# A graph attention layer rewritten: weighted sums one group behind the logits, rows weighted in place, gather buffers returned in quarters

## The chip, the core and the metric

The kernel runs on one core of a Trainium2 chip. The metric is the device time of one execution in microseconds (us); the time of the kernel before is the median of three runs. Engine names are those of the profile: PE is TensorE's matmul, PEld its weight load, DVE is VectorE, ACT is ScalarE, POOL is GpSimd, SP is SyncE. L854 is line 854 of the kernel before.

## The reference

A graph with 6250 nodes of 256 values and 106250 edges (source, destination and, for the first two layers, a weight), sorted by destination. Two residual parts, each behind a layer norm and a ReLU:

```python
# part 1: two graph convolutions (g1, g2), each y = segment_sum(h[src] * weight, dst), then a projection
# part 2, first layer (g3): attention with 4 heads of 64 values
h = (x @ gat_W).reshape(n, 4, 64)
logits = leaky_relu(a_src[src] + a_dst[dst], 0.2)         # one per edge and head
alpha = segment_softmax(logits, dst)                      # exp(logits - max over the destination) / sum
x1 = prelu(segment_sum(h[src] * alpha, dst) + gat_bias)
# part 2, second layer (g4): one head, q, k, v from x1
out = segment_sum(v[src] * segment_softmax(q[dst] . k[src]), dst) + x1 @ Wskip + bskip
```

Everything is float32.

## The kernel before

The edges are cut into 52 groups (`NGW`) of 16 columns (`UW`) of 128 edges. For each group POOL issues 16 indirect DMAs, the gathers, of 128 source rows each into one of four buffers (`NBW`) of `G`. The destinations of a group lie in a window of 128 nodes (rarely more: `nwin` says how many, `xb` how many extra ones came before). A one-hot matrix per column says which edge goes to which node of the window; with it TensorE scatters (adds the edges' rows into PSUM) and, transposed, spreads a value of the window's nodes to its edges.

The program is a table build (`prepare`), two convolutions (`gcn_layer`, g1 and g2), the attention layer g3 (`softmax_layer(..., gat=True)`) and the last layer g4 (`transformer_layer`). Each engine has its own loop over the groups, written out in the order in which that engine is to work, and engines meet by semaphores alone. In g3 the loop has four bodies a pass (`passes`, L832): body k makes the logits of group k and, in the same body, the sums of group k-1.

One body of g3 before, engine by engine:

- DVE (L1059 on): loads of table values (5 a body); the node work of the window before (`node_gat`, 18 operations, L963 to L996); the mask copy (L1075); the logits L (L1078); an If for extra windows (L1035); leaky ReLU; two segmented scans F and W (L1108, L1109); the index copy; half of the next group's one-hots (L944); the scans over the window's nodes (L1119 to L1125), which wait for PE's transposes of W; another If (L1020); the other half of the one-hots; the maxima (L1134 to L1139); then, after ScalarE's exponential, the weights and maxima into a copy `Gp` of the rows (L1147 to L1150) and the 16 columns of rows times their weights, four instructions (L1154), each one quarter. Behind the fourth one increment gives the whole buffer back to POOL (L1159).
- PE (L1221 on): 16 score columns (L1230) and 16 add columns (L1249), two matmul instructions each; an If (L1255) after the first half; the transposes of W (L1277, L1278) for the scans, the node's transposes (L1197), the product with `wqk` (L1209, L1210), another If (L1320), the transposes of In and Out (L1337, L1338) and of the next one-hots (L1187).
- ACT: the node's exponential (L1360), an If (L1395), two copies out of PSUM for the node (L1366, L1370), the finished sums (L1378), the transposed one-hots (L1354), the exponential of the logits (L1423).
- POOL waits, before the first gather of group g, until group g-4 is weighted (`s_done`).

g4 is a layer of the newer kind already: its body adds a group's columns quarter by quarter, PE returns each quarter to POOL (L1851), the rows are not copied, and two window values come out of one table read (`load_pack`, L73). g1, g2 and g3 read each value by itself (`load_wide`, L105). No register can be used before its TENSOR_LOAD has come back.

Of the kernel before, what the change touches and what calls it, by code (L numbers as in the profile page):

```python
# [21 lines left out]
P = 128  # L22
# [497 lines left out]
def gcn_layer(nc, m, tag, layer):  # L520
# [7 lines left out]
    with ExitStack() as c:  # L528
# [33 lines left out]
        def _(sp):  # L562
# [28 lines left out]
            with sp.Fori(0, NGW) as k:  # L591
                d0, nwin, base, last = load_wide(nc, m, sp, k, ("d0", "nwin", "base", "last"))
# [10 lines left out]
        def _(dve):  # L603
# [50 lines left out]
            with dve.Fori(0, NGW) as k:  # L654
                nwin, base = load_wide(nc, m, dve, k, ("nwin", "base"))
# [21 lines left out]
        def _(pe):  # L677
# [31 lines left out]
            with pe.Fori(0, NGW // NBW) as t:  # L709
                for b in range(NBW):  # L710
                    nwin, base = load_wide(nc, m, pe, t * NBW + b, ("nwin", "base"))
# [22 lines left out]
        def _(act):  # L734
# [23 lines left out]
            with act.Fori(0, NGW) as k:  # L758
                nwin, base = load_wide(nc, m, act, k, ("nwin", "base"))
# [11 lines left out]
def softmax_layer(nc, m, tag, gat):  # L771

    HH = H if gat else 1
    RW_ = AGW if gat else RW
    SW = HC + 1 if gat else RW
    table = m.t3 if gat else m.t4
    LD = 16 if gat else 32
    ST = 32 if gat else 16
    KN = 16 if gat else 5
    KK = 12 if gat else 9  # L780
    NQ = UW // QW
    GL = UW * 16
    with ExitStack() as c:
# [3 lines left out]
        G = sb("G", [P, NBW, UW, RW_])  # L787
        oh, ohx, ohT = sb("oh", [P, 2, UW, P]), sb("ohx", [P, UW, P]), sb("ohT", [P, UW * P])
        relx, scol, stage = sb("relx", [P, UW]), sb("scol", [P, HH]), sb("stage", [P, RW_])
        relz = sb("relz", [P, UW])  # L790
        win, winx = sb("win", [P, 2, H if gat else RW]), sb("winx", [P, H if gat else RW])
        mkr = sb("mkr", [HH, 2, 3 * (P + 1)])
        L, F, W, M, W2 = (sb(n, [P, HH, UW]) for n in ("L", "F", "W", "M", "W2"))
        T = sb("T", [P, 2, HH, UW])
        z = sb("z", [P, HH, UW + 1])
        run, In, Lb, Out = sb("run", [HH, P + 1]), sb("In", [HH, P]), sb("Lb", [HH, P + 1]), sb("Out", [HH, P])
        if gat:
            mkx = sb("mkx", [P, 2, HH, UW])
            Gp = sb("Gp", [P, UW, AGW])
            rec = sb("rec", [P, AGW])  # L800
            v, v2, t4, lt, q = sb("v", [P, D]), sb("v2", [P, D]), sb("t4r", [P, RW]), sb("lt", [P, 2, P]), sb("q", [P, RW])
# [26 lines left out]
        uh = lambda t_: t_.rearrange("p h u -> p u h")  # L828
        flat = lambda t_: t_.rearrange("p h u -> p (h u)")
        cols = lambda t_, k: t_[:, bass.ds(k * UW, UW)]  # L830

        def passes(eng, body):  # L832

            body(0, 0, 0, 0, agg=False)
# [1266 lines left out]
```

## Time and profile before

| | |
|---|---|
| median of 3 runs (lowest, highest) | 6393.99 us (6369.94, 6403.17) |
| the profiled execution, its span | 6392.3 us, 6390.5 us |
| mean granted TensorE clock | 0.740 of full speed |
| busy: PE, DVE, ACT, POOL | 4026 us (63%), 2605 us (41%), 881 us (14%), 3249 us (51%) |
| bytes moved | 586 MB, 92 GB/s over the span |

The four layers follow one another: g1 from 168 to 1400 us of the span, g2 to 2797, g3 from 2798 to 4721, g4 from 4721 to the end. No engine is busy for the whole span, so the shares of the page say little; a layer is read from its own stretch, group by group. "Idle before" in a row is how long that engine sat still just before, and the arrow names what came last. "issue" and "remote" are names for idle time that ends at nothing the profile shows.

### The profile page before, as it was taken

What the parts mean: (1) busy time and instruction counts of PE and PEld (TensorE: products, weight loads), DVE (VectorE), ACT (ScalarE), POOL (GpSimd) and SP (SyncE); (2) the same over time, 40 slices, a digit from 0 to 9 for tenths busy, and PEclk for the clock granted to TensorE, in tenths of its full rate; (3) what the DMA queues carried; (4) which work ended last, traced back from release to release, by engine and by line L of the source; (5) the groups of instructions that cost most, each with busy time, mean ns of one, the idle gap of its engine ahead of it and who ended that gap; (6) DMA issues with size and microseconds to landing.
All of it is one profiled execution on the core that took longest, in us unless ns stands there. A gap on an engine that the chain in (4) does not pass through costs nothing. (4 is left out here: it accounts for less than half of the span.)

```text
span 6390.5 us, 79383 instructions
## 1 busy us (share of the span) xinstructions
PE 4026.4 (63%) x16038; PEld 3022.2 (47%) x16039; DVE 2605.2 (41%) x9965; ACT 881.0 (14%) x2343; POOL 3248.5 (51%) x3401
## 2 busy tenths in 40 slices
PE   1344444453666666645766666766757777877778
PEld 1233333342444444434555555555635555655566
DVE  8233333342333333324444444444434444444444
ACT  4000000000000000001011010101002222222222
POOL 2666666646666666634434444443333544554452
PEclk6677777775767676767677676677668888888888
DMA  5333333333333333322222222222222333333332
GB/s 150 116 110 111 112 111 109 112 90 106 111 114 111 113 111 114 109 66 71 77 68 75 74 71 77 69 77 71 67 60 70 90 86 86 91 91 86 86 88 59
DMA packets 323608, 586.18 MB, mean 92 GB/s; under 512 B 82891, under 2 KB 216070, under 8 KB 322950
## 3 DMA queue, kind: packets, MB, share of 16 engines
q0 software_dynamic: 159744, 440.25, 25.0%
q1 hardware_dynamic: 144153, 125.73, 6.4%
q10 hardware_dynamic: 19056, 12.87, 0.7%
q8 instruction: 239, 3.92, 0.3%
q14 instruction: 416, 3.41, 0.2%
HBM read 514.81 MB, written 63.78 MB: 91 GB/s over the span
## 5 line engine op out<-in xcount | busy, mean ns | idle before, releaser
L558 POOL DMA_INDIRECT g_G<-t,srcI x1664 | 1615.3, 971 | 868.8 <-issue 478.6
L854 POOL DMA_INDIRECT g_G<-t,srcI x832 | 801.1, 963 | 1003.3 <-DVEq L1159 764.1
L1509 POOL DMA_INDIRECT g_G<-t,srcI x832 | 790.5, 950 | 799.2 <-PE g_ps L1851 512.8
L725 PE MATMUL g_ps<-g_G,g_oh 128*128 128x256 f32 x3328 | 887.5, 426 | 11.3 <-DMA g_G<-t,srcI 5.7
L610 DVE TENSOR_SCALAR g_oh<-iota,g_relx,g_wx 128x128 f32<-128x128 f32 x1664 | 462.9, 357 | 1002.6 <-DMA in_endI<-ends_in 638.6
L1840 PE MATMUL g_psA<-g_win,g_ohT 128*128 128x257 f32 x1664 | 588.5, 446 | 375.7 <-issue 230.6
L725 PEld LDWEIGHTS g_ps<-g_G,g_oh 128*128 128x128 f32 x3328 | 725.8, 221 | 189.3 <-issue 58.5
L1590 DVE CUSTOM_DVE_ANT_0 g_junk<-g_G,g_psA 128x257 f32<-128x257 f32 x832 | 350.9, 422 | 850.4 <-PE g_psA L1840 478.4
L1249 PE MATMUL g_ps<-g_Gp,g_oh 128*128 128x264 f32 x1664 | 557.1, 497 | 31.3 <-issue 31.0
L682 PE MATMUL g_psT<-ident,g_a 128*128 128x128 f32 x106 | 41.8, 394 | 834.3 <-DVE g_a L617 605.8
L1840 PEld LDWEIGHTS g_psA<-g_win,g_ohT 128*128 128x128 f32 x1664 | 309.7, 214 | 472.7 <-issue 280.0
L1851 PE MATMUL g_ps<-g_G,g_oh 128*128 128x257 f32 x1664 | 528.3, 408 | 1.4 <-ACT g_stage L1959 1.4
L1249 PEld LDWEIGHTS g_ps<-g_Gp,g_oh 128*128 128x128 f32 x1664 | 408.4, 254 | 130.1 <-issue 37.6
L682 PEld LDWEIGHTS g_psT<-ident,g_a 128*128 128x128 f32 x106 | 17.7, 167 | 875.5 <-issue 875.5
L1851 PEld LDWEIGHTS g_ps<-g_G,g_oh 128*128 128x128 f32 x1664 | 338.8, 206 | 80.4 <-issue 25.6
L1230 PE MATMUL g_psA<-g_win,g_ohT 128*128 128x4 f32 x1664 | 326.7, 332 | 18.3 <-issue 10.2
L1230 PEld LDWEIGHTS g_psA<-g_win,g_ohT 128*128 128x128 f32 x1664 | 322.3, 301 | 18.1 <-issue 9.2
L944 DVE TENSOR_SCALAR g_oh<-iota,g_relx 128x128 f32<-128x128 f32 x832 | 177.6, 285 | 362.9 <-DMA g_G<-t,srcI 206.8
L1963 ACT ACTIVATE g_oh<-g_oh,g_p 128x128 f32<-128x128 f32 x832 | 253.9, 390 | 6.4
L1578 DVE TENSOR_SCALAR g_oh<-iota,g_relx 128x128 f32<-128x128 f32 x832 | 250.2, 303 | 0.0
L1154 DVE TENSOR_TENSOR g_Gp<-g_G,g_psP 128x1024 f32<-128x1024 f32 x208 | 238.7, 1201 | 0.0
L765 ACT ACTIVATE g_stage<-g_ps 128x256 f32<-128x256 f32 x104 | 40.0, 384 | 1375.2 <-DMA in_endI<-ends_in 1008.4
(289 smaller groups left out, 4657.2 us busy)
## 6 DMA issues: line engine op xcount, KB each, us to landing
g_G<-t,srcI POOLq DMA_INDIRECT x3328
g_own<-t SPq DMA_DIRECT2D x159, 128.0 KB
t<-g_t SPq DMA_DIRECT2D x53, 132.0 KB
g_rec<-t SPq DMA_DIRECT2D x53, 132.0 KB
g_rec<-h SPq DMA_DIRECT2D x53, 128.5 KB
x<-g_o SPq DMA_DIRECT2D x53, 128.5 KB
g_rec<-x SPq DMA_DIRECT2D x53, 128.5 KB
t<-g_t4r SPq DMA_DIRECT2D x53, 128.5 KB, 2.3
```

Of the source, the lines that this page charges most:

```text
L558: pool.indirect_dma_start(G[:, b, u, :], None, table, IOA(ap=m.srcI[:, g * UW + u:g * UW + u + 1], axis=0)).then_inc(s_g[b][u // QW], 16)
L610: nc.vector.tensor_scalar(oh[:, u, :], m.iota[:], relx[:, u:u + 1], wx[:, u:u + 1], ALU.is_equal, ALU.mult).then_inc(s_oh, 1)
L725: last = nc.tensor.matmul(ps[:, 0:D], oh[:, u, :], G[:, b, u, :], start=(u == 0), stop=(u == UW - 1))
L854: pool.indirect_dma_start(G[:, b, u, :], None, table, IOA(ap=m.srcI[:, g * UW + u:g * UW + u + 1], axis=0)).then_inc(s_g[b], 16)
L1230: last = nc.tensor.matmul(psA[:, u * H:u * H + H], ohT[:, u * P:u * P + P], win[:, b % 2, :], start=True, stop=True)
L1249: last = nc.tensor.matmul(ps[:, 0:RW_], lhs, rows_of(bp, u), start=(u == 0), stop=(u == UW - 1))
L1509: pool.indirect_dma_start(G[:, b, u, :], None, m.t4, IOA(ap=m.srcI[:, g * UW + u:g * UW + u + 1], axis=0)).then_inc(s_g[b][u // QW], 16)
L1578: return nc.vector.tensor_scalar(oh[:, b % 4, u, :], m.iota[:], relx[:, b % 2, u:u + 1], None, ALU.is_equal)
L1590: nc.vector.tensor_tensor_reduce(out=junk[:, u % 2, :], in0=G[:, b, u, :], in1=psA[:, u % 2, 0:RW], scale=1.0, scalar=0.0, op0=ALU.mult, o ...
L1840: nc.tensor.matmul(psA[:, u % 2, 0:RW], ohT[:, u, :], win[:, r, :], start=True, stop=True).then_inc(s_pa, 1)
L1851: last = nc.tensor.matmul(ps[:, 0:RW], oh[:, b2, u, :], G[:, b2, u, :], start=(u == 0), stop=(u == UW - 1))
L1963: last = nc.scalar.activation(src[:, u, :], src[:, u, :], ACT.Copy, scale=p[:, r, u:u + 1])
```

## The change

`gcn_layer` (g1, g2): on SP, DVE, PE and ACT the two table reads for the number of windows and the base become one packed read; the base is worked out from it by an addition.

`softmax_layer` becomes `gat_layer`, for g3 alone. Its main parts:

```diff
 # gcn_layer, each of four engines
-                nwin, base = load_wide(nc, m, dve, k, ("nwin", "base"))
+                nwin, past = load_pack(nc, m, dve, k)
+                base = past + k
 # POOL
                 if g >= NBW:
-                    pool.wait_ge(s_done, g - NBW + 1)
+                    pool.wait_ge(s_ok, g - NBW + 1)
                 for u in range(UW):
+                    if g >= NBW and u % QW == 0:
+                        pool.wait_ge(s_aq, (g - NBW) * NQ + u // QW + 1)
 # DVE, body k
+                    dve.wait_ge(s_exp, k)
+                    nc.vector.tensor_tensor(G[:, b1, :, ROW:AGW], uh(M[:]), <lastE of k-1>, ALU.mult).then_inc(s_lastM, 1)
+                    weigh(k - 1, b1, 0)
+                    weigh(k - 1, b1, 1)
...                     <scol>; <L of k, waits for all four quarters and s_pa>
+                    weigh(k - 1, b1, 2)
+                    logits_more(k, nwin, xb, xb1)          # the If for extra windows
...                     <leaky ReLU, F>
+                    weigh(k - 1, b1, 3)
...                     <W>
+                    node_maxima(n1)
...                     <run, Lb, In, Out, copy>
+                    one_hot(k + 1, b + 1, 0)
+                    node_factors(n1)
+                    one_hot(k + 1, b + 1, 1)
...                     <T, W2, M, z>
+                    node_rows(n1)
+                    one_hot(k + 1, b + 1, 2)
+                    node_prelu(n1)
+                    one_hot(k + 1, b + 1, 3)
+                    nc.vector.tensor_copy(relx[:, r], cols(m.relW, k + 2)).then_inc(s_relx, 1)
+                    aggregate_more(k - 1, nwin1, xb1, xb + nwin - 1 + xb1)      # an If
+            def weigh(k, b, q):                            # rows times p, in place in G, p in PSUM
+                nc.vector.tensor_tensor(rows, rows, <p of quarter q>, ALU.mult).then_inc(s_gp, 1)
 # PE, body k
+                    with pe.If(nwin1 < 2):
+                        pe.sem_inc(s_ok, 1)
+                    turn_hot(k, b, NQ - 1)
+                    nc.tensor.matmul(psF, m.ones[0:1, :], pf[:], start=True, stop=True).then_inc(s_pf, 1)
+                    score(k, kh, b, NQ - 1)
...                     <If for extra windows>
+                    for q in range(3):
+                        add(q)                             # each ends in s_aq + 1
...                     <transposes of W>
+                    add(3)
...                     <transposes of In, Out>
+                    turn_hot(k + 1, b + 1, 0)
+                    turn_hot(k + 1, b + 1, 1)
+                    score(k + 1, khn, b + 1, 0)
+                    turn_hot(k + 1, b + 1, 2)
+                    score(k + 1, khn, b + 1, 1)
+                    node_turn(n1)
+                    score(k + 1, khn, b + 1, 2)
+                    node_multiply(n1)
...                     <If for extra windows>
 # ACT
+                    nc.scalar.activation(mkx[:], <mask of k, once per head>, ACT.Copy).then_inc(s_mkx, 1)
+                    nc.scalar.activation(p, z[:, :, 0:UW], ACT.Exp)
+                    nc.scalar.activation(pf[:], z[0:1, :, UW], ACT.Exp)
+                    nc.scalar.activation(heads(G[:, b, :, 0:ROW])[:, :, :, HC], uh(z[:, :, 0:UW]), ACT.Exp).then_inc(s_exp, 1)
+                for h in range(H):                         # node_own: the window's own rows
+                    last = nc.scalar.activation(v2[:, h * HC:h * HC + HC], rec[:, h * SW:h * SW + HC], ACT.Copy, scale=e[:, 1, h:h + 1])
```

The copy `Gp` is gone: the weights, the maxima and the weighted rows are written into `G` itself. ACT's order in a body is: evict quad 3, If, mask copy, node exponential, evict quad 0, own rows, evict quad 1, the three exponentials, the finished sums, evict quad 2, the node's two copies, If. A body of g3 reads two packed values per engine where there were five reads. Chains of one shared counter become a semaphore for each step. The first and the last body stay outside the loop.

## Rows read from the trace of the kernel before

**Rows 1.** Busy by stretch: length, busy PE, PEld, DVE, ACT, POOL, clock, DMA.

```profile
2798.00:4721.00 1923.00, 1271.93 (x5312) 1020.65 (x5312) 894.02 (x3034) 198.55 (x472) 801.69 (x835) 0.69 0.26 71
4721.00:6390.00 1669.00, 1254.14 (x5477) 938.06 (x5477) 712.27 (x3543) 436.18 (x1250) 791.05 (x835) 0.86 0.31 85
```

**Rows 2.** Who waited for whom, g3: total us, times, longest.

```profile
POOL g_G L854 <- DVEq L1159: 764.1, 47, 30.8
```

**Rows 3.** Timeline of POOL in g3: start, length, instruction, [idle before, what ended it].

```profile
3703.59 0.95 POOL L854 DMA_INDIRECT g_G<-t,srcI  x1 [0.30 <-issue]
3718.68 0.95 POOL L854 DMA_INDIRECT g_G<-t,srcI  x1 [14.14 <-DVEq L1159]
```

**Rows 4.** Timeline of DVE in g3, same group.

```profile
3706.02 0.47 DVE L1119 TENSOR_TENSOR_SCAN g_run<-g_mkr,g_run,g_psR 4x128 f32<-4x128 f32 x1 [3.35 <-issue]
...
3708.28 1.66 DVE L944 TENSOR_SCALAR g_oh<-iota,g_relx 128x128 f32<-128x128 f32 x8 [0.64 <-DVE g_run L1125]
3711.49 0.29 DVE L1134 TENSOR_TENSOR g_T<-mkFL,g_psR 128x128 f32<-128x128 f32 x1 [1.56 <-PE g_psR L1338]
...
3713.67 4.59 DVE L1154 TENSOR_TENSOR g_Gp<-g_G,g_psP 128x1024 f32<-128x1024 f32 x4
```

**Rows 5.** Timeline of PE in g3, the same group.

```profile
3695.69 0.27 PE L1278 MATMUL g_psR<-ident,g_W 128*4 128x128 f32 x1
3695.80 0.38 PE L1197 MATMUL g_psN<-ident,g_t4r 128*128 128x128 f32 x2
```

**Rows 6.** Timeline of ACT in g3, the same group.

```profile
3707.43 0.38 ACT L1366 ACTIVATE g_lt<-g_psN 128x256 f32<-128x256 f32 x1 [19.52 <-remote]
```

**Rows 7.** Timeline of DVE late in g3, after the last gather.

```profile
4629.52 0.46 DVE L1119 TENSOR_TENSOR_SCAN g_run<-g_mkr,g_run,g_psR 4x128 f32<-4x128 f32 x1
...
4653.64 0.46 DVE L1119 TENSOR_TENSOR_SCAN g_run<-g_mkr,g_run,g_psR 4x128 f32<-4x128 f32 x1
```

**Rows 8.** Timeline of POOL, PE and ACT in g2, inside one run of gathers.

```profile
2050.11 1.00 POOL L558 DMA_INDIRECT g_G<-t,srcI  x1 [3.37 <-ACTq L766]
...
2056.64 0.42 PE L683 MATMUL g_psT<-ident,g_o 128*128 128x128 f32 x1
...
2057.18 0.38 ACT L739 ACTIVATE g_lt<-g_psT 128x256 f32<-128x256 f32 x1 [4.20 <-PE g_psT L683]
```

**Rows 9.** Timeline of POOL in g4: gathers that begin or end a run.

```profile
5519.19 0.95 POOL L1509 DMA_INDIRECT g_G<-t,srcI  x1 [10.54 <-PE g_ps L1851]
...
5540.78 0.94 POOL L1509 DMA_INDIRECT g_G<-t,srcI  x1 [0.30 <-issue]
5551.09 0.95 POOL L1509 DMA_INDIRECT g_G<-t,srcI  x1 [9.36 <-PE g_ps L1851]
```

**Rows 10.** Timeline of PE and DVE in g4 across the end of a body.

```profile
5543.55 0.42 DVE L1590 CUSTOM_DVE_ANT_0 g_junk<-g_G,g_psA 128x257 f32<-128x257 f32 x1 [9.39 <-remote]
5544.03 1.23 PE L1840 MATMUL g_psA<-g_win,g_ohT 128*128 128x257 f32 x2 [7.43 <-DVE g_L L1590]
```

**Rows 11.** Costliest groups of instructions in g3: count, busy us, mean ns, idle before.

```profile
L1249 PE MATMUL g_ps<-g_Gp,g_oh 128*128 128x264 f32 x1664 | 557.1, 497 | 31.3 <-issue 31.0
L1230 PE MATMUL g_psA<-g_win,g_ohT 128*128 128x4 f32 x1664 | 326.7, 332 | 18.3 <-issue 10.2 <-ACT g_ohT L1354 7.9
L1187 PE MATMUL g_psT<-ident,g_oh 128*128 128x128 f32 x832 | 175.3, 375 | 44.6 <-issue 37.8 <-DVE g_oh L944 6.6
L1354 ACT ACTIVATE g_ohT<-g_psT 128x512 f32<-128x512 f32 x208 | 122.4, 597 | 136.4 <-DMA g_G<-t,srcI 71.0 <-PE g_psT L1187 42.8 <-issue 18.4
```

**Rows 12.** Table reads of DVE by line 108 in g1: count, min/median/max ns.

```profile
L108 DVEq TENSOR_LOAD <-ctw x98: 299/303/700, 182.5 to 1378.0; - x98
```

**Rows 13.** Timeline of POOL in g1 at the start of a run.

```profile
731.37 0.95 POOL L558 DMA_INDIRECT g_G<-t,srcI  x1 [3.76 <-ACTq L766]
```

**Rows 14.** DMA queues by kind: packets, MB, share; g1 (first), g3 (second).

```profile
q14 instruction: 9, 0.07, 0.0%
q14 instruction: 183, 1.50, 0.3%
```

More of the change, by code:

```diff
@@ L837, in passes, with parts @@
                     body(t * NBW + j, t + j // NBW, t * 2 + j // 2, j % NBW)
-            for k in range((NGW - 1) // NBW * NBW + 1, NGW):
-                body(k, k // NBW, k // 2, k % NBW, lead=k < NGW - 1)
-            body(NGW, NGW // NBW, NGW // 2, NGW % NBW, logits=False, lead=False)
+            for k in range((NGW - 1) // NBW * NBW + 1, NGW + 1):
+                body(k, k // NBW, k // 2, k % NBW)
+        def parts(k):
+            if not isinstance(k, int):
+                return True, True, True
+            return k < NGW, k >= 1, k + 1 < NGW
         @block.gpsimd
@@ L931, in _ @@
         def _(dve):
-            yk, yn, yx = Tally(dve, s_chain), Tally(dve, s_node), Tally(dve, s_xch)
-            def one_hot(k, b, quads):
-                for qd in quads:
-                    if not (isinstance(k, int) and k < 2):
-                        dve.wait_ge(s_aq if gat else s_gp, (k - 2) * NQ + qd + 1)
-                        hold(m, dve)
-                    for u in range(qd * QW, qd * QW + QW):
-                        last = hot(b, u)
-                    last.then_inc(s_oh, 1)
@@ L943, in hot, with one_hot @@
-            def hot(b, u):
-                return nc.vector.tensor_scalar(oh[:, b % 2, u, :], m.iota[:], relx[:, u:u + 1], None, ALU.is_equal)
+            y = Tally(dve, s_node)
+            def one_hot(k, b, q):
+                if not (isinstance(k, int) and k < 2):
+                    dve.wait_ge(s_aq, (k - 2) * NQ + q + 1)
+                    hold(m, dve)
+                for u in range(q * QW, q * QW + QW):
+                    last = nc.vector.tensor_scalar(oh[:, b % 2, u, :], m.iota[:], relx[:, b % 2, u:u + 1], None, ALU.is_equal)
+                last.then_inc(s_oh, 1)
@@ new lines, in turn_hot, with score @@
+            def turn_hot(k, b, q):
+                pe.wait_ge(s_oh, k * NQ + q + 1)
+                if q >= 2 or not (isinstance(k, int) and k == 0):
+                    pe.wait_ge(s_oT, k * NQ + q - 1)
+                hold(m, pe)
+                turn_quad(oh[:, b % 2], q, s_T)
+            def score(k, kh, b, q):
+                if q == 0:
+                    pe.wait_ge(s_win[b % 2], kh * 16 + 16)
+                pe.wait_ge(s_oT, k * NQ + q + 1)
+                hold(m, pe)
+                for u in range(q * QW, q * QW + QW):
+                    last = nc.tensor.matmul(psA[:, u * H:u * H + H], ohT[:, u, :], win[:, b % 2, :], start=True, stop=True)
+                if q == NQ - 1:
+                    last.then_inc(s_pa, 1)
@@ L1427, in body @@
[L1427 to L1433 removed]
+                            finish(n1 + i)
+                            node_evict(n1 + i)
+                            node_result(n1 + i)
```

762 lines of the change are left out of this document (313 added, 449 removed).

## The prediction, made blind

> **What bounds the kernel now.** I read the busy shares first: no engine is full, so nothing follows from them alone, and the layers had to be read one by one. The stretches [rows 1] give g3 1923 us and g4, with as many groups and nearly the same PE work (1272 against 1254 us busy), 1669 us. g3 runs at a granted clock of 0.69, g4 at 0.86. The list of waits then shows g3's own limit: POOL sits still for 764.1 us until DVE gives a buffer back, 47 times, 16.3 us each [rows 2]. A gather takes 0.95 us and 0.30 to the next [rows 3], so 16 take 20.0 us, and a group's period in g3 is 20.0 + 16.3 = 36.3 us. The gathers set the floor, the chain between two runs of gathers sets the rest.
>
> That chain is read in the timelines of one group. The run of gathers ends at 3703.59 + 0.95 = 3704.54 [rows 3]. PE's transposes of W had run by 3695.96 [rows 5], yet DVE's scans, which need them, start at 3706.02 [rows 4], 10.1 us later; ScalarE's copy of the node's transposes starts 11.2 us after they ran [rows 5, 6]. Both are let go 1.5 to 2.9 us after the gathers end. Then everything runs in a row: scans, one-hots, maxima from 3711.49, weighting from 3713.67 to 3718.26, and POOL starts 0.42 us later [rows 3, 4]. Where no gathers run, late in g3, the same code takes 4653.64 - 4629.52 = 24.1 us a group [rows 7]. So in g3 half the chain is held up while POOL issues, and the other half holds up POOL.
>
> Gathers alone don't do this. In g2, 6.5 us into a run of them, ScalarE follows PE's transposes by 0.1 us [rows 8]. What differs is that g3's PE has passed an If shortly before (L1255, ahead of its second half of adds). g4 shows the same at its body's end, where the Ifs and the loop stand: DVE is still for 9.39 us and PE for 7.43, until 2.3 us after the run ends at 5541.72 [rows 9, 10]. I read it so: an engine that passes a branch while POOL issues gathers gets on again only about 2 us after the run.
>
> **The change part by part.** *Return by quarters.* Removed is the path exponential, copies, four weightings (4.59 us), return of the whole buffer. POOL now starts when PE has added the first quarter of group k-1. PE's busy time is 24.5 us a group [rows 1], of it scores 6.3, adds 10.7 and transposes of one-hots 3.4 [rows 11]. The order is packed as in g4, so I take g4's clock: 24.5 x 0.69 / 0.86 = 19.7 us. Call b the start of a run. Before b stand the last quarter of transposes and scores and the first quarter of adds, (6.3 + 10.7 + 3.4) / 4 x 0.8 = 4.1 us; 15.6 us remain. PE's If for extra windows stands directly ahead of the first add, when POOL is idle, so the transposes of W come out, in body order about 4 us into the run, with no branch of PE's behind them in that run. This is where the 10 us go. Next late is the end of the body: PE reaches its closing If at b + 15.6, within the run, which ends at b + 20.0, and gets on at b + 22.3 as in g4. There follow two packed reads (0.3 us each by DVE's row [rows 12]), the 4.1 us above, one eviction of 0.6 [rows 11], about 0.6 for branches and waits (my estimate; between the 0.1 of rows 8 and the 1.56 ahead of the maxima in rows 4) and 0.4 to POOL's start: 28.6 us a group.
>
> The other end for the period is g4's whole, 5551.09 - 5519.19 = 31.9 us [rows 9], which has in it what my chain leaves out (the loop's jump, DVE held at its own branch). DVE has more to do here than in g4, 17.2 us against 13.7 a group [rows 1]; three fewer reads (0.9 us) and three dropped copies take it to about 16. I take 31.0, near g4's row. Saving: 47 x (36.3 - 31.0) = 249 us.
>
> *Edits I cost at nothing.* ScalarE gets seven more small instructions a group (two exponentials, the mask, four own rows). Bounds are 0 and 0.6 us each, nearest rows 0.38 and 0.6 [rows 6, 11]; I take 0.3, so 2.1 us. It is busy 3.8 us a group [rows 1] and hidden by its idle time. The mask copy stands before the scan F; were it late by one eviction, 47 x 0.6 = 28 us come back. POOL's five waits instead of one: behind them only gathers are queued, which are needed three bodies later, so the wait by itself holds up no engine; a wait costs 0 to 0.4 us by the return in rows 3 and 4, I take 0. The added semaphore waits on DVE and SP's later window load lie beside DVE's spare 15 us a group; one microsecond on the chain would be 47 us. The first filling of four buffers stays, and the last three groups keep their 24 us: 0, between -15 and +15.
>
> *Packed reads in g1 and g2.* One read fewer, 0.30 us [rows 12], against one or two register operations, in 104 groups. If all of it stood on the chain between two runs (POOL idles 3.76 us there [rows 13]) it were worth 31 us; it may cost 10. Most reads fall inside a run, so I take -10.
>
> Sum, against the profiled execution: 6392.3 - 249 - 10 = 6133, say 6135 us. The span leaves 1.8 us outside it, and the median of the runs is 1.7 above that execution, so no correction is needed.
>
> The branch is also where the Trainium skill speaks (Runtime: NRT & Kernel Launch, section Instruction fetch mechanics): a taken branch whose target is outside the two loaded pages must fetch the page by DMA before it goes on. The trace agrees that g3 fetches, 183 instruction packets on one queue against 9 in g1 [rows 14], but not that this is long by itself: with the gathers gone the same branches fit in 24.1 us [rows 7]. By that rule alone, a loop of four bodies that stays outside the pages keeps its stall, and rival A below has less chance than the tail suggests.
>
> **The rivals.**
> A. *No hold-up left.* If the closing Ifs fell after the run, the period would be that of the tail, 24.1 us, or PE's 19.7 plus waits. For: rows 7, and g2's prompt answer [rows 8]. Against: 15.6 us of PE work is shorter than a run of 20.0, and g4 still stalls. Price 47 x 12.2 = 573 us: about 5810 us. Chance 0.08.
> B. *The hold-up moves into the middle: slower.* DVE's If for extra windows stands between weightings 2 and 3, some 1 to 2 us after b, and the weighting of the last quarter, scan W and with it PE's transposes are behind it. If DVE, or what it releases on PE, is held there until the run ends, the chain from the scans on begins at b + 20 + 1.5 as now, and is longer than now: after the maxima come half the one-hots (eight columns, 1.66), about seven node operations (0.3 each between L1134 and L1119, 2.1), two reads 0.6, one weighting 1.15, its add 2.5 and 0.4, together 8.4, where now 4.59 + 0.42 = 5.0 stand [rows 4, 12]. That is +3.4 us a group: 36.3 + 3.4 = 39.7, 6392 + 47 x 3.4 - 10 = 6542 us. It decides at the If: if the transposes of W reach DVE within 8 us of b, it doesn't happen. For: g4's DVE stalls at a branch [rows 10]. Against: in g3 now DVE passes the same If in the run and W reaches PE before 3695.7, 9 us before the run's end [rows 5]. Where only the third quarter waits, POOL stops after 12 gathers and lets DVE go early, and the period ends near today's: 6340 to 6425. Chance 0.23: 0.13 at the full price or close to it, 0.10 near today's time.
> C. *DVE sets the period.* With 16 us of work, its waits for its own results and one stall, 33.5 to 35.5 us: 6250 to 6345. Chance 0.09.
>
> **How the numbers follow.** The forecast has 0.60, with periods of 28.6 to 33.3 us, so 6020 to 6240. Faster by over 0.5% (below 6362; half a percent is about what a measurement of this kernel can tell from no change) is the forecast, A and C, 0.77; of B's milder half 0.09 lies within 0.5%, and slower is 0.14. The range of 5940 to 6385 takes in the forecast, C and the milder B up to no change, and leaves out most of A and the full B, 2 in 10. The likeliest case's own range is 6020 to 6240.
>
> **What would show it.** In the changed profile g3's stretch should be near 1923 - 249 = 1675 us, POOL's wait there 47 x 11 = 517 us and ended by PE's adds; its clock should rise from 0.69 towards 0.86. The scans over the window's nodes should start well inside a run of gathers, 5 to 8 us after it begins, and ScalarE's copy of the node's transposes should not wait for the run's end by 10 us. PE's longest gap should stand at its closing Ifs and end about 2 us after the run. g1 and g2 should keep their length within 30 us together. It is wrong if the scans again start 1.5 us after a run (rival B), if runs follow each other with gaps under 5 us (A), or if g3 shortens as told but g4, g1 or g2 change by more than 30 us.

## The result and the profile after

The kernel after takes 6666.32 us (median of 8 runs, 6655.99 to 6685.22), the kernel before on the same chip 6394.63. The ratio is 1.043, with a 95% interval of 1.0413 to 1.0447: 4.3% slower, where 6135 us, faster, was forecast.

A layer is compared by POOL's first gather of one group to that of the next, as a mean over groups 4 to 51, worked out from POOL's records:

| us a group | g1 | g2 | g3 | g4 |
|---|---|---|---|---|
| before | 23.81 | 24.53 | 36.25 | 30.84 |
| after | 23.90 | 24.39 | 40.73 | 31.64 |

So g3, which was to fall to 31.0 us, rose to 40.73. From its first gather to its last it took 1803.3 us before (2798.8 to 4602.1) and 2032.6 after: +229. g4, whose code is the same, took 1588.5 before and 1623.6 after: +35. These two are the loss.

Two parts of the page: the queues that carry instructions (packets, MB, share), and in the list of the costliest groups the gathers of g3 (count, busy us, mean ns, idle us before them and what ended most of it):

```profile
q14 instruction: 406, 3.33, 0.2%
q8 instruction: 147, 2.41, 0.2%
...
L844 POOL DMA_INDIRECT g_G<-t,srcI x832 | 792.6, 953 | 1241.2 <-PE g_ps L1186 977.0
```

The stretches of g3 and g4 (length, busy PE, PEld, DVE, ACT, POOL, clock, DMA share, GB/s), which answer to [rows 1]:

```profile
2793.00:4950.00 2157.00, 1304.26 (x5312) 1035.92 (x5312) 793.41 (x2879) 274.85 (x840) 793.67 (x837) 0.62 0.23 63
4950.00:6662.00 1712.00, 1258.59 (x5477) 942.39 (x5477) 709.39 (x3543) 437.50 (x1250) 791.01 (x832) 0.85 0.30 82
```

POOL's wait at the start of a group went from 764.1 us [rows 2] to 977.0. By 47 groups that is 16.3 to 20.8, and 20.0 + 20.8 = 40.8 is the new period: a group's loss is in that one wait, which TensorE's adds end. No engine has so much more work: VectorE has 100 us less, TensorE 32 more at a lower clock (0.62 for 0.69), ScalarE 76 more and is busy 275 of 2157 us. TensorE is busy 1304 of 2157 us. It isn't full; it is late. Nor are more instructions fetched: 406 + 147 packets over the span, where the page of before has 416 + 239.

One group shows where. POOL's timeline: the run's first and last gather, and the first of the next run.

```profile
3379.34 0.95 POOL L844 DMA_INDIRECT g_G<-t,srcI  x1 [21.56 <-PE g_ps L1186]
...
3398.15 0.94 POOL L844 DMA_INDIRECT g_G<-t,srcI  x1 [0.30 <-issue]
...
3418.16 0.95 POOL L844 DMA_INDIRECT g_G<-t,srcI  x1 [19.07 <-PE g_ps L1186]
```

VectorE's timeline over the same group:

```profile
3382.59 0.47 DVE L1063 TENSOR_TENSOR_SCAN g_run<-g_mkr,g_run,g_psR 4x128 f32<-4x128 f32 x1 [3.43 <-PE g_psR L1223]
...
3389.53 0.29 DVE L1087 TENSOR_TENSOR g_T<-mkFL,g_psR 128x128 f32<-128x128 f32 x1 [2.92 <-remote]
...
3390.91 0.16 DVE L1101 TENSOR_TENSOR g_z<-g_psR,g_M 128x4 f32<-128x4 f32 x1
3398.18 0.87 DVE L962 SCALAR_TENSOR_TENSOR g_v<-g_stage,g_e,g_v 128x64 f32<-128x64 f32 x4 [7.11 <-issue]
```

The scans start at 3382.59, 3.25 us into the run, and the whole softmax of the window is done by 3391.1, where [rows 4] has the scans 1.5 us behind the run. That half of the change works. Now TensorE and ScalarE:

```profile
3382.06 0.27 PE L1222 MATMUL g_psR<-ident,g_W 128*4 128x128 f32 x1
...
3385.12 0.65 PE L1132 MATMUL g_psT<-ident,g_oh 128*128 128x128 f32 x4
3386.76 0.63 PE L1132 MATMUL g_psT<-ident,g_oh 128*128 128x128 f32 x4 [0.98 <-DVE g_oh L915]
3397.18 1.84 PE L1148 MATMUL g_psA<-g_win,g_ohT 128*128 128x4 f32 x8 [9.80 <-issue]
3400.88 1.08 PE L1132 MATMUL g_psT<-ident,g_oh 128*128 128x128 f32 x4 [1.85 <-issue]
...
3413.51 6.81 PE L1186 MATMUL g_ps<-g_G,g_oh 128*128 128x264 f32 x16
```

```profile
3396.49 0.60 ACT L1273 ACTIVATE g_ohT<-g_psT 128x512 f32<-128x512 f32 x1 [17.00 <-DMA g_xin<-x_in]
3396.98 1.05 ACT L1285 ACTIVATE g_v<-g_rec,g_e 128x64 f32<-128x64 f32 x4
3402.17 0.60 ACT L1273 ACTIVATE g_ohT<-g_psT 128x512 f32<-128x512 f32 x1 [4.13 <-PE g_psT L1132]
3402.66 0.22 ACT L1335 ACTIVATE g_psP<-g_z 128x64 f32<-128x64 f32 x1
```

The one-hot transposes stand in TensorE's records at 3385.12 and 3386.76. ScalarE, idle for 17.00 us, copies the first at 3396.49, 11 us after its record, and the second at 3402.17, 3 us after the run. The label "DMA g_xin" on that idle time names another releaser, but what the copy waits for in the code is TensorE's increment; the second copy's label says so, and the trace has that semaphore's updates at 3396.37 and 3402.05, 0.1 us ahead of the two copies. Then the scores, the second half's transposes and the first quarter's adds follow one another until 3418. The increments come late in the same way as those of the transposes of W did before [rows 5, 6], but they are others, and behind them stands nearly all of TensorE's work for a group. The list of waits of g3 says the same over all groups (total us, times, longest):

```profile
POOL g_G L844 <- PE g_ps L1186: 935.7, 45, 25.9
ACT g_ohT L1273 <- DMA g_xin<-x_in: 846.1, 66, 22.7
...
PE g_psA L1148 <- issue: 514.9, 48, 15.0
```

In this run of gathers TensorE passes no branch; its branch records nearest to it stand at 3373.22 and 3406.01. That is what the prediction hadn't seen, and the experiments begin there.

### The profile page after: what moved, and what is told of

It reads as the page before. It is cut to its first block and busy times, and to the rows that moved or that the text cites. A ratio compares the mean times of both kernels' runs of the same rounds, so it can differ in the third digit from the quotient of the medians.

```text
span 6660.2 us, 78020 instructions
## 1 busy us (share of the span) xinstructions
PE 4068.8 (61%) x16038; PEld 3045.2 (46%) x16039; DVE 2499.0 (38%) x9810; ACT 958.6 (14%) x2711; POOL 3253.9 (49%) x3401
## 3 DMA queue, kind: packets, MB, share of 16 engines
q0 software_dynamic: 159744, 440.25, 24.1%
## 5 line engine op out<-in xcount | busy, mean ns | idle before, releaser
L558 POOL DMA_INDIRECT g_G<-t,srcI x1664 | 1628.9, 979 | 853.4 <-issue 478.6
L844 POOL DMA_INDIRECT g_G<-t,srcI x832 | 792.6, 953 | 1241.2 <-PE g_ps L1186 977.0
L729 PEld LDWEIGHTS g_ps<-g_G,g_oh 128*128 128x128 f32 x3328 | 730.0, 222 | 191.4 <-issue 58.5
L1148 PE MATMUL g_psA<-g_win,g_ohT 128*128 128x4 f32 x1664 | 371.1, 346 | 671.9 <-issue 543.7
L1148 PEld LDWEIGHTS g_psA<-g_win,g_ohT 128*128 128x128 f32 x1664 | 372.5, 329 | 696.8 <-issue 696.8
L1763 PEld LDWEIGHTS g_psA<-g_win,g_ohT 128*128 128x128 f32 x1664 | 309.6, 214 | 526.7 <-issue 355.9
L1186 PE MATMUL g_ps<-g_G,g_oh 128*128 128x264 f32 x1664 | 524.8, 477 | 0.0
L1186 PEld LDWEIGHTS g_ps<-g_G,g_oh 128*128 128x128 f32 x1664 | 389.1, 242 | 87.7
L1774 PEld LDWEIGHTS g_ps<-g_G,g_oh 128*128 128x128 f32 x1664 | 341.0, 208 | 81.4 <-issue 25.6
L1273 ACT ACTIVATE g_ohT<-g_psT 128x512 f32<-128x512 f32 x208 | 123.5, 594 | 1243.2 <-DMA g_xin<-x_in 942.1
L1132 PE MATMUL g_psT<-ident,g_oh 128*128 128x128 f32 x832 | 181.8, 358 | 148.2 <-DVE g_oh L915 93.2
L1501 DVE TENSOR_SCALAR g_oh<-iota,g_relx 128x128 f32<-128x128 f32 x832 | 253.4, 306 | 2.1 <-issue 2.0
L1012 DVE TENSOR_TENSOR g_G<-g_G,g_psP 128x1024 f32<-128x1024 f32 x208 | 246.9, 1208 | 0.0
```

The source lines that it names most:

```text
L558: pool.indirect_dma_start(G[:, b, u, :], None, table, IOA(ap=m.srcI[:, g * UW + u:g * UW + u + 1], axis=0)).then_inc(s_g[b][u // QW], 16)
L729: last = nc.tensor.matmul(ps[:, 0:D], oh[:, u, :], G[:, b, u, :], start=(u == 0), stop=(u == UW - 1))
L844: pool.indirect_dma_start(G[:, b, u, :], None, m.t3, IOA(ap=m.srcI[:, g * UW + u:g * UW + u + 1], axis=0)).then_inc(s_g[b][u // QW], 16)
L1148: last = nc.tensor.matmul(psA[:, u * H:u * H + H], ohT[:, u, :], win[:, b % 2, :], start=True, stop=True)
L1186: last = nc.tensor.matmul(ps[:, 0:AGW], oh[:, b1 % 2, u, :], G[:, b1, u, :], start=(u == 0), stop=(u == UW - 1))
L1501: return nc.vector.tensor_scalar(oh[:, b % 4, u, :], m.iota[:], relx[:, b % 2, u:u + 1], None, ALU.is_equal)
```

## The experiments

Letters in the expectations name the theories of the experiments, as each puts them, not the rivals of the prediction. Ratios are to the kernel before, run beside each, with 95% intervals; periods are those of g3 unless said. The experiments ran on several chips, where the kernel before takes 6344 to 6395 us and its own period is 36.06 or 36.25 (two profiles), so periods of different runs are compared to some 0.2 us and no closer.

**The branches.** The edit, in the new attention layer alone: each group's number of windows is a constant, so that TensorE, VectorE and ScalarE have neither the Ifs nor the packed reads. No window of this data has an extra part, so nothing else is left out.

```diff
-                nwin, xb = load_pack(nc, m, pe, k)
+                nwin, xb = 1, 0
-                    with pe.If(nwin1 < 2):
-                        pe.sem_inc(s_ok, 1)
+                    pe.sem_inc(s_ok, 1)
-                    with pe.If(nwin > 1):
...
```

> The new attention layer with the number of windows taken as 1 and the extra ones as 0 on TensorE, VectorE and ScalarE, so that their table reads and all their Ifs in that layer are gone (no window of this data has an extra part, so nothing else changes). Theory A, instructions in short supply: when POOL issues a run of gathers, TensorE has a limited store of instructions and gets new ones slowly, with or without a branch. Then the third layer's period stays at 38 to 41 us and the time at 6580 to 6670 us. Theory B, branches: TensorE is late because it passed its Ifs shortly before the run. Then the period falls to 29 to 33 us and the time to 6230 to 6330 us. Theory C, order alone: ScalarE's exponentials stand behind two evictions and the chain is long by itself; then this run changes nothing, 6620 to 6670.

Measured: 6567.33 us, 1.034 (1.0322 to 1.0359), period 39.55. The gathers' row on its page:

```profile
L844 POOL DMA_INDIRECT g_G<-t,srcI x832 | 791.5, 951 | 1185.2 <-PE g_ps L1166 923.5
```

The wait for the adds is 923.5 us for 977.0. All the Ifs and reads of the bodies are worth some 1.2 us a group of 40.7. The loop's own jump stays, once in four bodies: TensorE's branch records are now 161 us apart (3325.07, 3486.07), and the groups take 39.4 to 39.8 us in each of the four places. So the reading on which the forecast was built, that TensorE is late because it passed a branch, falls for the new layer. In the kernel before the jump does seem to cost something: the group right behind it takes 41.7 us in the mean, the other three of four 34.2 to 34.5.

**Gathers spread, with the new layer.** Quarters 1 to 3 of a group's gathers each wait for one more of TensorE's increments as well (the transposes of In and Out, the node's transposes, the node's product), so that a run never has sixteen in a row.

```diff
+                        if u // QW == 1:
+                            pool.wait_ge(s_bt, g - NBW + 2)
+                        if u // QW == 2:
+                            pool.wait_ge(s_turn, g - NBW + 1)
+                        if u // QW == 3:
+                            pool.wait_ge(s_prod, g - NBW + 1)
```

> The new kernel with POOL's second, third and fourth quarter of each group also waiting for TensorE's transposes of In and Out, for the node's transposes and for the node's product of the same body, so that a run of 16 gathers becomes four runs of 4 with gaps. Theory A (short supply in a long run): the lateness of TensorE's increments goes, the period is 29 to 34 us although POOL is given more waits, and the time 6200 to 6400 us. Theory B (branches): no branch is moved, the period stays at 40 us or grows by the waits, 6650 to 6750 us. Theory C (order alone): POOL only waits longer, 6650 to 6800 us.

Measured: 5980.91 us, 0.943 (0.941 to 0.945), period 28.11, better than either end expected. Its waits:

```profile
POOL g_G L850 <- PE g_psN L1162: 177.4, 47, 4.1
POOL g_G L850 <- PE g_ps L1192: 143.4, 46, 5.3
POOL g_G L850 <- PE g_psR L1236: 89.1, 46, 2.3
```

POOL now waits three times a group, 409.9 us in all over 47 groups, or 8.7 each, where it waited 20.8 at once. With POOL waiting more often the kernel is 9.6% faster than with the change as it stood (0.943 / 1.043).

**Gaps that are tied to nothing.** The added waits of the last experiment could have ordered something by accident. So instead POOL fills a tile of its own, 3000 values in 2.59 us, ahead of quarters 1, 2 and 3, in the new layer and in the old one.

```diff
 # new layer (the old one has: if g >= NBW and u % QW == 0 and u)
+                        if u:
+                            if slept:
+                                pool.wait_ge(s_idle, slept)
+                            nc.gpsimd.memset(idle[:], 0.0).then_inc(s_idle, 1)
+                            slept += 1
```

> The new kernel with POOL clearing 3000 values of a spare tile (some 2.5 us each by the 5.4 us of the 6400 values in the table build) ahead of the second, third and fourth quarter of each group in the third layer: the run of 16 gathers is cut into four of 4 with gaps that are tied to nothing. Theory A (a long run of gathers starves TensorE, a gap restores it): the period falls from 40 us to 29 to 34, the time to 0.95 to 0.99 of the kernel before. Theory D (it was the tying to TensorE's progress that helped, since gathers then miss its critical stage): no better than the new kernel, or worse by the 7.5 us a group, 1.04 to 1.10 of the kernel before.

> The kernel before with the same three clearings of 3000 values between the quarters of each group's gathers in its third layer. Theory A: the scans and ScalarE's copy come in the run instead of behind it, the run grows by 7.5 us to 27.5, the chain behind it shrinks from 16 us to some 5 to 9: period 33 to 36.5 us, 0.975 to 1.00 of the kernel before. Theory D, or branches as the cause: the chain still waits for the run's end, period 43 to 44 us, 1.05 to 1.06 of the kernel before.

Measured: the new layer 6190.14 us, 0.9757 (0.9728 to 0.9786), period 32.10; the old one 5959.74, 0.9386 (0.9356 to 0.9416), period 28.54. Work that nobody needs, three pieces of 2.6 us on POOL in every group, takes 6% off the kernel before. POOL's timeline in the old layer with gaps:

```profile
3401.21 1.16 POOL L861 DMA_INDIRECT g_G<-t,srcI  x1 [0.30 <-issue]
3402.36 2.59 POOL L859 MEMSET g_idle<- 1x3000 f32 x1
3405.11 0.95 POOL L861 DMA_INDIRECT g_G<-t,srcI  x1 [0.16 <-issue]
```

A gap lengthens the step from gather to gather from 1.25 to 3.9 us (3402.36 stands right behind the gather's 1.16); from first to last gather a run takes 26.4 us for 19.0, about 2.5 us more for each gap, so sixteen gathers with three gaps take 20.0 + 3 x 2.5 = 27.5 us. The period of 28.54 is almost that: POOL has become the limit, and of the 16.3 us a group of waiting of [rows 2] 1 us is left (277.1 us idle before gathers in the layer, 229.5 of it POOL's own issue).

**Fewer gathers.** The new layer issues 4 instead of 16 gathers for each group from the fifth on; the rows of the other 12 columns are left out, and every other engine does its whole work.

```diff
+                    if g >= NBW and u % QW:
+                        continue
-                        dve.wait_ge(s_g[b][q], kq * GL + GL)
+                        dve.wait_ge(s_g[b][q], kq * 16 + GL)
```

> The new kernel with 4 instead of 16 gathers for each group from the fifth on in the third layer (the first column of every quarter; the other columns keep old rows): what the new order takes beside a run of 5 us. Theory A: period 23 to 27 us, 0.88 to 0.92 of the kernel before. Theory C (the chain is long by itself, whatever POOL does): 33 us or more, 0.97 or more.

Measured: 5994.83 us, 0.9446 (0.9417 to 0.9475), period 28.11 (27.3 to 27.7 in three of four groups, 30.0 in the one over the loop's jump). So the new order of work needs 28.1 us beside runs of four, and 12.6 of the 40.7 come with the run of sixteen; beside no gathers at all it was not timed. The old order with no gathers needs 24.1 [rows 7]; 23 to 27 was expected of the new one, a little too low. The stretches of g3 with gathers spread and with a quarter of them:

```profile
2761.00:4306.00 1545.00, 1231.47 (x5312) 984.44 (x5312) 782.92 (x2879) 288.44 (x840) 788.88 (x834) 0.67 0.34 88
2766.00:4312.00 1546.00, 1236.08 (x5312) 990.41 (x5312) 780.94 (x2879) 288.46 (x840) 242.71 (x259) 0.67 0.14 37
```

With the gathers spread the core's DMA moves 88 GB/s in this stretch, with a quarter of them 37, and the layer takes the same time. So it isn't the amount of data that costs the 12.6 us, but that the gathers stand in a row. Whether POOL's issuing or the transfers of such a run do it, no run tells apart.

**The packed reads alone**, in g1 and g2 of the kernel before, beside the kernel before run as one of the experiments to have its layers:

```diff
-                nwin, base = load_wide(nc, m, dve, k, ("nwin", "base"))
+                nwin, past = load_pack(nc, m, dve, k)
+                base = past + k
```

> The kernel before with only the packed table reads of the two convolutions. All theories: the first two layers keep their length within 10 us, 6375 to 6405 us. If the last layer, whose code is the same in both kernels, grows by some 30 us here as it does in the changed kernel, then the place of its code in the program matters and not the new layer.

> The kernel before, unchanged, for its layers' lengths on the chip of these runs. All theories: 1.00; the place where the packed reads gained 0.5% must show against it: in the first two layers, or in the last one, whose code is the same.

Measured: 6324.21 us, 0.9954 (0.9936 to 0.9972), and 6347.4, 1.0002 (0.9984 to 1.0019). g1 is at 23.64 us a group for 23.58, g2 at 23.91 for 24.46. But g2 is at 24.05 too in the old layer with gaps, which has no packed reads, and at 24.39 in the kernel after, which has them. Half a microsecond a group in g2 comes and goes with edits elsewhere, so these 22 us can't be put down to the reads. On another chip the three forms at the end of this section, which have them, are at 23.87 to 23.88 and 24.41 to 24.48, and the form with short gaps next, which has not, at 23.84 and 24.47: there the reads move nothing.

**How much of a gap is needed.** The old layer with short gaps, 1000 values in 0.92 us, three a group; the same gaps in g1 and g2 instead; long gaps in g4 instead.

```diff
+        idle = sb("idle", [1, 1000])   # g4: 3000
+                    if g >= NBW and u and u % 4 == 0:
+                        nc.gpsimd.memset(idle[:], 0.0).then_inc(s_idle, 1)
```

> The kernel before with three clearings of 1000 values (0.9 us each) between the quarters of each group's gathers in its third layer, instead of 3000 values (2.6 us measured) that gave a period of 28.5 us with POOL never waiting. If a gap restores TensorE's supply fully however short, POOL stays the bound and the period is 20.0 + 2.6 + some 1 to 2, 23 to 25 us, 0.905 to 0.925 of the kernel before. If the supply needs the time, the lateness is back in part: 30 to 34 us, 0.955 to 0.985.

> The kernel before with three clearings of 1000 values between the quarters of each group's gathers in the two convolutions (periods 23.6 and 24.5 us, of which POOL issues 20.0 and waits 3.5). Theory A (the wait there is TensorE's lateness as well): the wait goes, the run is 22.7 us, period 22.8 to 23.5, 0.99 to 0.997 of the kernel before. Otherwise the gap comes on top: 26 us, 1.03.

> The kernel before with three clearings of 3000 values between the quarters of each group's gathers in the last layer, where gathers already come as 4, 4 and 8 (period 30.4 us). Theory A: the lateness that goes with the run of 8 falls away, 27.5 to 29 us, 0.975 to 0.99 of the kernel before. Branches as the cause of the stall at the body's end there: 30.5 to 33 us, 1.00 to 1.02.

Measured, in that order: 6200.68 us, 0.9699 (0.9683 to 0.9716), period 32.25; 6358.32, 0.9942 (0.9925 to 0.9958), g1 at 23.78 and g2 at 23.99; 6400.47, 1.0012 (1.0001 to 1.0022), g4 at 30.71. Short gaps give back 4.0 us (36.25 to 32.25) where long ones gave 7.5 (36.06 to 28.54): a break in the run is not enough, its length counts. In g1 and g2 the gaps did not come on top of the period, which would have been 26 us: POOL's idle time other than its own issue, over both layers, fell from 868.8 - 478.6 = 390.2 us to 608.7 - 444.2 = 164.5, nearly what the fills take (266.7). So the waits there shrink with gaps too, but little is gained (that g2's 0.5 us is the gaps' doing is no surer than above). g4 gains nothing, against what the theory of the runs expected. Its stretch, and VectorE's one-hots in it, which take 303 ns each in the kernel before:

```profile
4737.00:6399.00 1662.00, 1284.68 (x5477) 939.09 (x5477) 911.35 (x3543) 431.60 (x1250) 1164.47 (x979) 0.88 0.32 85
...
L1585 DVE TENSOR_SCALAR g_oh<-iota,g_relx 128x128 f32<-128x128 f32 x832 | 474.5, 639 | 0.0
```

TensorE is busy 1285 of 1662 us at a clock of 0.88, close to before [rows 1]. POOL's idle time before gathers and fills is 317.4 + 109.2 us for 799.2, less by what the fills take (373.5). But the fills cost VectorE time: the same 3543 instructions take 911 us for 712. So this run doesn't show that g4 is free of the runs; the gaps may have given back what the fills took from VectorE and POOL. What limits g4 stays open.

**More instructions for TensorE.** In g1 of the kernel before, twenty semaphore increments a group more on TensorE, at a place where it waits for VectorE anyway.

```diff
+                        for j in range(20 if layer == 1 else 0):
+                            hold(m, pe)
```

> The kernel before with 20 more instructions on TensorE per group in the first convolution (increments of a semaphore that nobody waits for), at a place where TensorE waits 11 us for VectorE anyway. Theory A1, TensorE has some 50 instructions at hand when a run of gathers begins and gets more only slowly: the 20 are paid at some 0.4 to 0.7 us each, the period grows from 23.6 to 29 to 37 us, 1.04 to 1.11 of the kernel before. Theory A2, TensorE runs on time and only its increments are delivered late after some microseconds of a run: the 20 are hidden, 23.6 to 24.5 us, 1.00 to 1.008.

Measured: 6437.72 us, 1.0068 (1.0046 to 1.009), g1 at 23.94 for 23.8. The growth that A1 expected of the period did not come: the increments fell into idle time, and the time is the one that A2 expected. Most of the 43 us more are not in g1 (1225.3 us from first to last gather for 1218.4) but in g4, whose code is the same (1622.3 for 1588.5). But the records show how TensorE's sequencer gets on in a run of g1. The semaphore instructions of one helper line, within 40 us of this run and within g3 of the kernel after (duration in ns: least, median, most):

```profile
L98 PEldq EVENT_SEMAPHORE  x34: 5/51/736, 699.7 to 737.4; - x34
...
L98 PEldq EVENT_SEMAPHORE  x791: 51/51/15487, 2901.1 to 4797.1; - x198
```

In the kernel before the six of TensorE in this window all take 51 ns. Here the run of gathers goes from 711.30 to 731.6. A first dozen of increments follow the loop's jump at 0.15 us each; from 724.2 on, inside the run, nearly each takes 0.7 us and comes 0.7 to 1.4 us behind the last, until 732.8, 1.2 us after the run. Over groups 4 to 51 of this g1, 330 of 1847 records of TensorE's sequencer take 0.65 to 0.8 us, all but six of them within a run or 3 us behind it. Nothing makes an increment wait, so what is late here is the instruction itself. In g3 of the kernel after none of 1835 such records takes 0.65 to 0.8 us; there the trace shows the increments of matmuls late, not the sequencer slow. That both have one cause isn't shown.

**ScalarE's order.** In the kernel after, ScalarE's own rows and the exponentials stand behind the copies of the first two one-hot quarters, and so wait for them [the timeline above, 3402.66]. The edit moves them ahead.

```diff
-                if lead:
-                    evict(ohT, 0, (k + 1) * NQ, s_T, s_oT)
...
-                if lead:
-                    evict(ohT, 1, (k + 1) * NQ, s_T, s_oT)
...
+                if lead:
+                    evict(ohT, 0, (k + 1) * NQ, s_T, s_oT)
+                    evict(ohT, 1, (k + 1) * NQ, s_T, s_oT)
```

> The new kernel with one edit on ScalarE: the window's own rows and the three exponentials stand ahead of the evictions of quads 0 and 1 instead of between and behind them, the run of 16 gathers unbroken. If the order on ScalarE cost the new layer its 4.6 us a group (exponentials 23.3 us after the run's start although their input is there after 11 to 15), the period falls from 40.8 to 34 to 37 us, 0.98 to 1.01 of the kernel before. If TensorE's lateness alone sets it (its own score columns wait for the same evictions), 39 to 41 us, 1.03 to 1.045.

Measured: 6679.87 us, 1.0481 (1.045 to 1.0511), period 40.95. The gathers' row:

```profile
L844 POOL DMA_INDIRECT g_G<-t,srcI x832 | 795.0, 956 | 1249.6 <-PE g_ps L1186 985.1
```

The wait is 985.1 us, as long as before the edit. In one group the exponentials now come 14.8 us into the run (3403.36, a run from 3388.61), where they came 23.3 us into it, and the period is what it was. So ScalarE's order is not what holds the group.

**The best form.** The kernel before with the packed reads and gaps of three shapes: three of 2000 values, seven of 1000 (one every two columns), three of 3000.

```diff
+        idle = sb("idle", [1, 2000])   # then 1000, 3000
+                    if g >= NBW and u and u % 4 == 0:   # 1000: u % 2 == 0
```

> The kernel before with the packed reads in the convolutions and three clearings of 2000 values (1.7 us each by the 2.6 us of 3000) between the quarters of each group's gathers in the third layer. If the supply needs about 2 us of gap to be full, POOL is the bound: 20.0 + 5.2 and 1 to 2 us, 25.5 to 27.5 us, 0.915 to 0.93. If it grows with the gap's length, between the 32.3 us of 0.9 us gaps and the 28.5 of 2.6: 29.5 to 31.5, 0.945 to 0.96.

> The same with seven clearings of 1000 values, one ahead of every second column: 6 us of gaps in all, each only 0.9 us. If the total of the gaps counts, 27 to 29 us, 0.925 to 0.94; if one gap has to be long to help, 31 to 34 us, 0.955 to 0.985.

> The same with three clearings of 3000 values, that is the earlier run with gaps of 2.6 us and the packed reads: 28.5 us as there, and the packed reads' own 0.3 to 0.5%: 0.932 to 0.938 of the kernel before.

Measured: 5965.53 us, 0.9345 (0.9316 to 0.9375), period 27.53; 5946.16, 0.932 (0.9295 to 0.9345), period 27.15; 5982.34, 0.9381 (0.9357 to 0.9404), period 28.15. With [rows 1] at 1923 us, g3 of the best is:

```profile
2798.00:4288.00 1490.00, 1133.08 (x5312) 938.22 (x5312) 945.74 (x3034) 197.99 (x472) 1107.32 (x1173) 0.76 0.35 92
```

```profile
L866 POOL DMA_INDIRECT g_G<-t,srcI x832 | 797.1, 958 | 276.6 <-issue 202.3
```

POOL's idle time other than its own issue is 74.3 us for the whole layer, where [rows 2] has 764.1 in one row, and TensorE's clock rose from 0.69 to 0.76. The gaps of a group add up to 2.8 us (three short: period 32.25), 5.3 (three of 1.78: 27.53), 6.5 (seven short: 27.15) and 7.8 (three long: 28.15). So the sum of the gaps counts rather than the length of one, and above some 5 us POOL itself is near its limit: its idle time other than its own issue is 136.9, 74.3 and 26.9 us for the last three. The best beats the kernel before by 6.8%, and the kernel after by 10.6% (0.932 / 1.043 = 0.894).

**What the runs show together.** While POOL issues gathers back to back, what waits for TensorE gets on late after the first few dozen of TensorE's instructions. That the unbroken run does this is shown: spreading the gathers, gaps tied to nothing, and leaving three quarters of the gathers out each make a group of g3 7.5 to 12.6 us shorter, while taking out the Ifs makes 1.2 us and changing ScalarE's order nothing. More gaps give more of it back, until POOL itself is the limit.

What sets the onset is only argued. I counted, in the traces of before and after, how many records TensorE had (waits, increments, reads, register work, weight loads and matmuls) since a run's start when its first increment over 1 us late appeared: the median is 35 in g1, 54 in the old g3 and 62 in the new, and 63 in g2. In time that is 7.2, 7.0, 5.5 and 17.3 us. In g4, whose runs POOL's waits break after the fourth and the eighth gather, it is 113 records and 10.1 us from the run's start, 37 and 3.4 us from the last break. The times differ by five, the counts since the last break by less than two; and g2, whose TensorE issues few instructions, is the one that stays prompt for most of its run [rows 8]. So the onset goes rather with the instructions issued than with the time or a branch, but no run set that count. That TensorE runs short of instructions because they are fetched over something that the gathers use is my reading of it; no run shows the path, and it stays open. The Trainium skill (Runtime: NRT & Kernel Launch, section Instruction fetch mechanics) says that an engine's instructions are fetched ahead without the program's doing, at a cost that is mostly hidden, and that a taken branch out of the loaded pages stalls. Here the Ifs and reads are worth some 1.2 us a group, and the 0.7 us an instruction stand in straight code of g1; whether these are fetches no run shows.

The change is slower because of where it puts TensorE's work. A returned buffer now releases sixteen gathers in a row: in the group shown TensorE's last adds end 5.6 us after the run began (3384.26 + 0.71), and the gathers of the four quarters take 20. The next return needs 16 transposes, 16 scores and the first adds, all of which TensorE has to issue after that run has begun. Before, the adds came from a buffer of copies, and the return waited for VectorE's weighting but not for the adds.

## Why the prediction was wrong, step by step

- *POOL's floor of 20.0 us plus one wait makes the period.* Right: 20.0 + 20.8 = 40.8 against 40.73 measured. The wait is ended by TensorE's adds, as said; its size was 977.0 us, not 517.
- *Gathers alone don't do this; what differs is that PE has passed an If.* This is the step that failed. It rested on [rows 8], where g2 follows TensorE at once 6.5 us into a run, and on g3 and g4 having branches near their stalls. Without the Ifs the new layer keeps 39.55 us, and gaps without any change to a branch take the old one from 36.06 to 28.54. By the counts above the rows of g2 were prompt because TensorE had issued little in that run, not because it had passed no If; no run varied that.
- *PE reaches its closing If at b + 15.6, is held there, and gets on at b + 22.3.* It follows from the step above and failed with it. In the group shown TensorE's first scores stand at b + 17.8, its closing If at b + 26.7 and its adds at b + 34.2, and the longest gap (9.80 us) stands between transposes and scores, at no If.
- *The transposes of W come out about 4 us into the run.* Right: the scans are at b + 3.25. They are among the first things that TensorE does in a run, and by the counts above on time for another reason than the one given.
- *28.6 us from run to run.* Near the 28.1 us measured with gathers spread or a quarter of them, but by luck. Of the 28.6, 22.3 - 15.6 = 6.7 us are the hold-up at the closing If, which didn't happen; without it the sum is 21.9. In its place a term was mis-sized: TensorE's 24.5 us a group were cut to 19.7 for g4's clock of 0.86, but g3's clock did not rise. It is 23.7 us at 0.67 with the gathers spread (1231 / 52) and 25.1 at 0.62 in the kernel after (1304 / 52). With 23.7 the sum is 25.9, and the last 2.2 us are open.
- *ScalarE's added instructions and POOL's waits at nothing.* Nothing speaks against it for ScalarE (its order moved the period by 0.2 us; the instructions themselves no run took out). For POOL's waits the sign was missed: more of them would have been a gain, as the paced kernel shows.
- *Packed reads, −10 us.* g1 and g2 together changed by 52 x (0.09 − 0.14) = −3 us in the kernel after, and the reads alone changed the kernel by −0.46%. Both are within the bounds given, and on the chip of the last forms the reads moved nothing.
- *g4 unchanged.* Wrong by 35 us. Without branches in g3 it is at 1618 us from first to last gather, with spread gathers at 1583, before at 1588, and at 1622 in the kernel before with more instructions in g1 alone, each time by the same instructions. So an edit far from it moves it as much without the new layer; no run settles by what.
- *Rival B, slower at 6542.* The outcome was on its side, and it had 0.13 at this price. Its mechanism didn't happen: VectorE passes its If and the scans run early in the run, not after it. Rival A's period of 24.1 asked only that the Ifs fall after the run; the runs show that the hold-up goes with fewer gathers in a row, and that even then the new layer takes 28.1.
- *The likely range.* 5940 to 6385 excluded the outcome since the hold-up was given a place (a branch) that could be moved out of the run. Had it been left as "TensorE is late in any long run of gathers", the first question would have been how much of TensorE's work the change puts behind the start of a run: nearly all of it, and all of that ahead of the next return.

## What to carry to other kernels

Where a consumer acts on an engine's increment only about when another engine's run of DMA issues ends, test that run itself first, by a few idle instructions inside it: the test is a few lines, and here it was also the best form of the kernel. See in the profile what the idle work itself takes from the other engines, VectorE here. An engine's records can show a matmul long done while the increment that follows it is still to come, so read the time at which the waiting engine gets on. And before returning buffers earlier, ask what the returned buffer starts: here it starts a burst that delays the very work that must return the next one.

## What was not expected of the hardware

- In a run of gathers, 0.95 us each with 0.30 between them, TensorE's increments come late after its first few dozen instructions until 1 to 3 us after the run: in the group shown 10.6 and 14.7 us behind the matmuls' records (3385.77 to 3396.37, 3387.39 to 3402.05).
- In g1 with more increments the sequencer itself slows, to 0.7 us an instruction. SyncE's increments by the same line show the same 0.7 us in that window (median 700 ns of three in the kernel before and of five here), while VectorE's and ScalarE's have medians of 21 and 17 ns.
- Idle work on POOL is worth more than it costs: seven fills of 0.92 us in each group make g3 9 us a group shorter (36.25 to 27.15), and POOL, with 38% more busy time in the layer's stretch than before (1107 against 802 us), gets through it 433 us earlier (1490 against 1923).
- The fills are not free for VectorE: with three of 2.6 us a group in g4 its one-hots take 639 ns for 303.
- Not all layers gain: g1 with runs of the same sixteen gathers has 23.8 us with or without gaps, and g4 30.7 for 30.8; in both POOL's waits shrank by nearly what the fills take.
